# Layer statistics of the node rows moved from the node network into the first edge sums, in a graph network kernel

### What is the reference?

```python
edge_index = jnp.stack([src, dst])
h = jnp.maximum(_layernorm(x, axis=-1), 0.0)
# _L0_gnn_ref(h, edge_index, W1, b1, W2, b2):
agg = jax.ops.segment_sum(h[col], row, num_segments=h.shape[0])
out = agg + h
x = x + jnp.maximum(out @ W1 + b1, 0.0) @ W2 + b2
```

### What was edited?

In `first_sums` SyncE also loads node tiles of `x`, four per body (`PER`), into a part of the buffer `flags`, and VectorE takes their `bn_stats` in two halves (`node_stats`), one between the two parts of what was `front`, one ahead of `find(2)`. The results of all 98 tiles are kept; behind the loop means and variances of all of them are made at once, `Ln` and `Exp` too. The load of `flags` waits until that is done. In `first_mlp` the statistics, the moments and ScalarE's `rstd` step fall out; the centring and the scaling read `means` and `rstds`. `...` marks what is left out of the diff.

```diff
@@ -36,6 +36,9 @@
 CP = 125
 CHAIN = CP * NB
 CC = CHAIN // 2
+BN = P * NB
+BLK = FULL + 1
+PER = -(-BLK // BODIES)
...
+        means = sb("means", [P, BLK * NB])
+        rstds = sb("rstds", [P, BLK * NB])
...
+        at = v["ZEROS"] + PER * NB * F
+        XS = flags[:, v["ZEROS"]:at].rearrange("p (q g f) -> p q g f", q=PER, g=NB)
+        xst = flags[:, at:at + BLK * NB * 6].rearrange("p (t c) -> p t c", c=6)
+        xdf = sb("ns_df", [P, BLK * NB])
+        xm2 = sb("ns_m2", [P, BLK * NB])
...
+        def node_tiles(b, h):
+
+            for q in range(h * PER // 2, (h + 1) * PER // 2):
+                if not isinstance(b.i, int) or b.i * PER + q < BLK:
+                    tail = isinstance(b.i, int) and b.i * PER + q == FULL
+                    yield q, b.i * PER + q, TAIL if tail else P
...
@@ -789,14 +810,21 @@
                     sp.dma_start(ean[:, b.u].rearrange("p (k a) f -> p a k f", a=2)[:, a],
                                  ea_d[bass.ds(lo, GRP), :].rearrange("(k p) f -> p k f", p=P)).then_inc(ea_in[b.u], 16)
 
+            def load_rows(b):
+                for h in (0, 1):
+                    sp.wait_ge(s[f"seen{h}"], b.prev)
+                    for q, tile, n in node_tiles(b, h):
+                        sp.dma_start(XS[0:n, q], x[bass.ds(tile * BN, n * NB), :].rearrange("(p g) f -> p g f", g=NB)).then_inc(xs_in[q], 16)
+
             def store_e(b):
                 for l in range(L):
                     sp.wait_ge(s[f"e2_{l}"], b.now)
                     sp.dma_start(e_d[bass.ds(b.i + l * BODIES, 1)].rearrange("o p c -> (o p) c"), E2[:, l, :]).then_inc(e_out[l], 16)
 
-            staged(sp, BODIES, (1, load), (0, store_e))
+            staged(sp, BODIES, (1, load), (0, load_rows), (0, store_e))
             sp.wait_ge(flags_out, 16)
             sp.wait_ge(agg_zeroed, 16 * CLEARS)
+            sp.wait_ge(ns_var, 1)
             fv = flag_d.rearrange("(o a b c) -> o a b c", o=1, a=2, c=GRP)
             for a in (0, 1):
                 sp.dma_start(flags[a * F:(a + 1) * F, :].rearrange("p (b c) -> p b c", c=GRP),
...
@@ -890,6 +918,11 @@
 
             staged(act, BODIES, (0, back), (1, eat_set), (1, e_first(0)), (1, e_first(1)), (1, e_first(2)), (1, e_first(3)), (1, rstd),
                    (1, e_second(0)), (1, e_second(1)), (1, e_first(4)), (1, e_second(2)), (1, e_second(3)), (1, e_second(4)))
+            act.wait_ge(ns_var, 1)
+            nc.scalar.activation(xm2[:], xdf[:], ACT.Ln, bias=epsc[:, 0:1]).then_inc(ns_log, 1)
+            act.wait_ge(ns_log, 1)
+            nc.scalar.activation(rstds[:], xm2[:], ACT.Exp, scale=-0.5).then_inc(ns_log, 1)
+            act.wait_ge(ns_log, 2)
 
         @block.vector
         def _(dve):
...
@@ -998,6 +1032,20 @@
                 nc.vector.scalar_tensor_tensor(first[:], cnt[:], 0.5, okm[:], ALU.is_lt, ALU.mult).then_inc(s["firsts"], 1)
                 dve.wait_ge(s["firsts"], b.now)
                 nc.vector.tensor_tensor(rel[:], away[:], first[:], ALU.mult).then_inc(s["rels"], 1)
+
+            def node_stats(h):
+
+                def step(b):
+                    for q, tile, n in node_tiles(b, h):
+                        dve.wait_ge(xs_in[q], b.value("xs_in", (b.i + 1) * 16))
+                        at = tile * NB
+                        for g in range(NB):
+                            nc.vector.bn_stats(xst[0:n, bass.ds(at + g, 1), :].rearrange("p o c -> p (o c)"), XS[0:n, q, g, :])
+                    dve.drain()
+                    dve.sem_inc(s[f"seen{h}"], 1)
+                return step
+
+            def front_add(b):
                 dve.wait_ge(s["rels"], b.now)
                 dve.wait_ge(s["added"], b.older)
                 nc.vector.tensor_tensor(addi[:, b.u, :], rel[:], spare[:], ALU.add).then_inc(s["addrs"], 1)
...
@@ -1033,11 +1081,16 @@
                 return step
 
             dve.wait_ge(places_set, 1)
-            staged(dve, BODIES, (1, front), (0, find(0)), (0, find(1)), (0, find(2)), (1, passed_tiles))
+            staged(dve, BODIES, (1, front), (0, node_stats(0)), (1, front_add), (0, find(0)), (0, find(1)), (0, node_stats(1)), (0, find(2)), (1, passed_tiles))
             dve.wait_ge(s["found2"], BODIES + CREDIT)
             for r in range(3):
                 dve.wait_ge(s[f"counted{r}"], BODIES + CREDIT)
 
+            nc.vector.tensor_tensor(means[:], xst[:, :, 1], xst[:, :, 4], ALU.add)
+            nc.vector.tensor_tensor(xdf[:], xst[:, :, 1], xst[:, :, 4], ALU.subtract)
+            link(nc.vector.tensor_tensor(xm2[:], xst[:, :, 2], xst[:, :, 5], ALU.add))
+            link(nc.vector.scalar_tensor_tensor(xdf[:], xdf[:], 0.25, xdf[:], ALU.mult, ALU.mult))
+            nc.vector.scalar_tensor_tensor(xdf[:], xm2[:], 1.0 / F, xdf[:], ALU.mult, ALU.add).then_inc(ns_var, 1)
             link(nc.vector.tensor_tensor(BA[:], BA[:], WS[:], ALU.add))
             link(nc.vector.scalar_tensor_tensor(okall[:], WS[:], 0.0, okall[:], ALU.is_gt, ALU.mult))
             link(nc.vector.scalar_tensor_tensor(BA[:], BA[:], -float(FAR), okall[:], ALU.add, ALU.mult))
...
@@ -1174,11 +1226,11 @@
         OT = sb("fm_OT", [P, 512])
         R = sb("fm_R", [P, 2, 512])
         Y = sb("fm_Y", [P, 2, NB, F])
-        t = norm_tiles(sb, NB, "fm")
+        ctr = sb("fm_ctr", [P, NB, F])
 
         x_in = [sem(f"x_in{w}") for w in range(4)]
         y_out = [sem("y_out0"), sem("y_out1")]
-        body_sems = NORM_SEMS + ("act_in", "with_sums", "turned", "turned_set", "hidden", "hidden_set", "mlp", "out_set", "natural", "sum_set")
+        body_sems = ("centred", "act_in", "with_sums", "turned", "turned_set", "hidden", "hidden_set", "mlp", "out_set", "natural", "sum_set")
         s = {k: sem(k) for k in body_sems}
         yclear = sem("yclear")
 
...
@@ -1225,15 +1277,13 @@
             def front(b):
                 n = nparts(b)
                 dve.wait_ge(x_in[b.w], b.in4(2))
-                norm_stats(nc, dve, t, s, b, X[:, b.w], 0, NB, n).then_inc(s["stats"], 1)
-                norm_moments(nc, dve, t, s, b, NB, n)
-                nc.vector.scalar_tensor_tensor(t["ctr"][0:n], over(t["tw"][0:n], F), -0.5, X[0:n, b.w], ALU.mult, ALU.add).then_inc(s["centred"], 1)
+                mean = means[0:n, bass.ds(b.i * NB, NB)]
+                nc.vector.scalar_tensor_tensor(ctr[0:n], over(mean, F), -0.5, X[0:n, b.w], ALU.mult, ALU.add).then_inc(s["centred"], 1)
 
             def relu_norm(b):
                 n = nparts(b)
                 dve.wait_ge(s["centred"], b.now)
-                dve.wait_ge(s["rstd"], b.now)
-                nc.vector.scalar_tensor_tensor(H[0:n], t["ctr"][0:n], 0.0, over(t["rs"][0:n], F), ALU.max, ALU.mult).then_inc(s["act_in"], 1)
+                nc.vector.scalar_tensor_tensor(H[0:n], ctr[0:n], 0.0, over(rstds[0:n, bass.ds(b.i * NB, NB)], F), ALU.max, ALU.mult).then_inc(s["act_in"], 1)
 
             def add_sums(b):
                 n = nparts(b)
...
@@ -1254,9 +1304,6 @@
         def _(act):
             nc.scalar.preload_act_table_set(ACT_SET)
 
-            def rstd(b):
-                norm_rstd(nc, act, t, s, b, NB, epsc, nparts(b))
-
             def turned(b):
                 n = nparts(b)
                 act.wait_ge(s["turned"], b.now)
...
@@ -1276,7 +1323,7 @@
                 act.wait_ge(s["natural"], b.prev)
                 nc.scalar.activation(OT[:, 0:4 * n], PS[2][:, 0:4 * n], ACT.Identity, bias=b20[:, 0:1]).then_inc(s["out_set"], 1)
 
-            staged(act, BLK, (1, turned), (0, out_turned), (2, rstd), (1, back))
+            staged(act, BLK, (1, turned), (0, out_turned), (1, back))
 
         @block.tensor
         def _(pe):
...
```

More of the change, by code:

```diff
@@ L518, in first_sums @@
     flip, ones, crossc = (v[k] for k in ("flip", "ones", "crossc"))
+    means, rstds = v["means"], v["rstds"]
     rhs, rcross, rlast, wrow, coefc = (v[k] for k in ("rhs", "rcross", "rlast", "wrow", "coefc"))
@@ L591, in first_sums @@
         ea_in = [sem("ea_in0"), sem("ea_in1")]
+        xs_in = [sem(f"xs_in{q}") for q in range(PER)]
+        ns_var, ns_log = sem("ns_var"), sem("ns_log")
         e_out = [sem(f"e_out{l}") for l in range(L)]
@@ L597, in first_sums @@
         body_sems = NORM_SEMS + ("sc_set", "eqs", "cnts", "oks", "firsts", "rels", "addrs", "act_in", "selected", "summed",
-                                 "ea_turned", "eat_set", "copied", "added", "over", "sp_set") + E_SEMS + tuple(
+                                 "ea_turned", "eat_set", "copied", "added", "over", "sp_set", "seen0", "seen1") + E_SEMS + tuple(
                                      f"{k}{r}" for r in range(3) for k in ("search", "hits", "found", "counted"))
@@ L903, in _ @@
             nc.vector.memset(G[:], 0.0).then_inc(g_clear, 1)
+            nc.vector.memset(xst[:, FULL * NB:BLK * NB, :], 0.0)
             dve.wait_ge(raw_in, 16 * 10)
@@ L1160, in first_mlp @@
     x, agg_d, x1_d = (v[k] for k in ("x", "agg_d", "x1_d"))
-    ident, epsc, w10, w20, b10, b20 = (v[k] for k in ("ident", "epsc", "w10", "w20", "b10", "b20"))
```

(4 more changed lines are left out.)

### What did one profiled run look like?

How to read it: one execution, slowest core, us unless ns; L and a number is a source line. 1 busy time by engine, 2 the same in 40 slices (tenths; PEclk the granted TensorE clock), 3 DMA queues, 4 the chain that set the end, 5 groups by cost and what they waited for, 6 DMA issues and landing times.

```text
span 4057.6 us, 56700 instructions
## 1 busy us (share of the span) xinstructions
PE 2545.5 (63%) x11786; PEld 1284.3 (32%) x11786; DVE 2538.2 (63%) x10962; ACT 2055.8 (51%) x5418; POOL 2063.2 (51%) x2017
## 2 busy tenths in 40 slices
PE   3777777717777266666657777577757777433332
PEld 2343443402222123332323433334424444211111
DVE  3444454429999366666658888588858888422322
ACT  0322222216656267676647777577757777322221
POOL 1577777610000576666235453554425444377776
PEclk9988888859999567666679898799879889665665
DMA  7444444434555233233223332333332333212210
GB/s 294 118 91 88 86 97 82 103 88 172 175 172 175 87 89 104 88 95 102 84 85 112 111 111 79 91 112 112 110 91 79 111 111 99 87 52 64 65 55 24
DMA packets 267872, 421.30 MB, mean 104 GB/s; under 512 B 109621, under 2 KB 120217, under 8 KB 265410
## 3 DMA queue, kind: packets, MB, share of 16 engines
q1 hardware_dynamic: 173862, 349.69, 26.5%
q0 software_dynamic: 80000, 36.56, 6.6%
q10 hardware_dynamic: 13808, 33.23, 2.1%
HBM read 242.38 MB, written 202.86 MB: 110 GB/s over the span
## 4 chain that ended last, share of the span: by engine, by line
PE 19%; DVE 17%; ACT 14%; issue 10%; DMA 3%; POOL 3%; DVEq 0%; ACTq 0%; POOLq 0%; SPq 0%
PE bank L1581 4%; PE banks L1625 4%; PE bank L1583 3%; ACT ly_ST L1702 3%; DVE ly_t_st L1849 3%; DVE ly_ON L1923 3%; ACT ly_SQ L1742 3%; ACT ly_HB L1690 2%; ACT ly_NS L1721 2%; ACT ly_NS L1713 2%; DVE ly_t_st L1844 2%; DVE ly_WT L1895 2%; POOL ly_ST L1518 2%; DMA ly_ST<-st_d,ly_gi 2%; PE banks L1634 1%
## 5 line engine op out<-in xcount | busy, mean ns | idle before, releaser
L1518 POOL DMA_INDIRECT ly_ST<-st_d,ly_gi x800 | 860.5, 1076 | 666.8 <-DMA ly_ST<-st_d 349.5
L1625 PE MATMUL banks<-rhs,ly_TT 64*125 64x320 f32 x1600 | 408.4, 589 | 365.6 <-ACT ly_SQ L1742 345.2
L1505 POOL DMA_INDIRECT ly_X<-x_d,ly_gi x400 | 414.2, 1036 | 131.8 <-issue 122.2
L829 POOL DMA_INDIRECT agg_d<-fs_sums,fs_addi x200 | 330.4, 1652 | 192.2 <-DMA agg_d<-fs_sums,fs_addi 73.4
L1895 DVE TENSOR_REDUCE ly_WT<-ly_SQ 125x10 f32<-125x640 f32 x400 | 325.0, 813 | 84.6 <-ACT ly_SQ L1742 83.1
L1742 ACT ACTIVATE ly_SQ<-banks 125x640 f32<-125x640 f32 x400 | 279.1, 698 | 106.3 <-PE banks L1625 98.1
L1625 PEld LDWEIGHTS banks<-rhs,ly_TT 64*125 64x125 f32 x1600 | 153.7, 222 | 565.8 <-issue 563.4
L1555 PE MATMUL bank<-ident,ly_ST 128*128 128x128 f32 x500 | 91.8, 314 | 350.8 <-DMA ly_ST<-st_d,ly_gi 326.7
L1849 DVE BATCH_NORM_STATS2 ly_t_st<-bank 128x6 f32<-128x64 f32 x1000 | 142.0, 212 | 247.6 <-PE bank L1604 247.6
L1498 POOL COPY ly_gi<-srci 128x8 int32 (+1 forms) x25 | 5.1, 205 | 549.5 <-DVE ly_SS L1785 488.0
L835 POOL DMA_INDIRECT fs_G<-in_x_dram,fs_gi x200 | 219.2, 1096 | 61.6 <-issue 50.9
(11 more groups left out here) (346 smaller groups left out, 6620.0 us busy)
## 6 DMA issues: line engine op xcount, KB each, us to landing
ly_ST<-st_d SPq DMA_DIRECT2D x100, 512.0 KB, 5.6
st_d<-ly_NS SPq DMA_DIRECT2D x77, 512.0 KB, 6.3
e_d<-fs_E SPq DMA_DIRECT2D x125, 256.0 KB, 2.1
ly_E<-e_d SPq DMA_DIRECT2D x125, 256.0 KB, 8.3
st_d<-ly_NS SPq DMA_DIRECT2D x25, 1024.0 KB, 7.8
out_dram<-ly_ON SPq DMA_DIRECT2D x102, 250.0 KB
x_d<-fm_Y SPq DMA_DIRECT2D x99, 256.0 KB, 2.0
agg_d<-flags ACTq DMA_DIRECT2D x16, 1566.5 KB, 30.5
```

The lines of the kernel that those rows point to most:

```text
L829: pool.indirect_dma_start(out=agg_d, out_offset=bass.IndirectOffsetOnAxis(ap=addi[:, b.u, k:k + 1], axis=0), in_=sums[:, b.u, k, :], in_of ...
L1505: pool.indirect_dma_start(out=X1[:, b.w, k, :], out_offset=None, in_=x1_d, in_offset=bass.IndirectOffsetOnAxis(ap=gi[:, b.w, k:k + 1], axi ...
L1518: pool.indirect_dma_start(out=ST[:, b.w, k, :], out_offset=None, in_=st_rows, in_offset=bass.IndirectOffsetOnAxis(ap=gi[:, b.w, k:k + 1], ...
L1625: last = nc.tensor.matmul(NODE[a][0:CP, 0:LEAD], TT[a * F:(a + 1) * F, b.w, q * CP:(q + 1) * CP], rhs[a * F:(a + 1) * F, :], start=True, s ...
```

### What were the times without the change?

| | busy us | share of the span |
|---|---|---|
| TensorE matmul (PE) | 2545.5 | 63% |
| VectorE (DVE) | 2538.2 | 63% |
| ScalarE (ACT) | 2055.8 | 51% |
| GpSimd (POOL) | 2063.2 | 51% |

### What did the forecast say?

VectorE was taken to bound the node network, and after the change a ring of TensorE and ScalarE. The terms -100 + 12 + 7 = -81 us gave 3980 us, expected between 3940 and 4030 us.

### What happened to the run time?

New time over old: 0.9757, so faster.

The changed kernel takes 3962.04 us (median of 4 runs, 3956.33 to 3970.82) against 4061.7 us (4 runs, 4048.84 to 4074.16): ratio 0.9757, 95% interval 0.9721 to 0.9793. The profiled execution took 3964.38 us.

A forecast was written before the change was run, and what follows sets the result against it.

The forecast's parts named there:

- VectorE bounds the node network, at 4.50 us a body: Node network before the change: VectorE is busy 141.65 of 150 us, 33.4 bodies of 4.50 us each.
- a ring of TensorE and ScalarE: Node network after the change: second product 1.08, next first product 1.13, clipping 1.10 us and handing over, 3.45 to 3.5 us.
- the 0.15 us that it estimated for handing over: Node network: estimated time for handing over between TensorE's products and ScalarE's clipping, 0.15 us within 3.45 to 3.5 us.
- the traffic rising to about 225 GB/s: Node network: loads rise from 174 GB/s to about 225 GB/s, which the rows do not show this stage sustaining.
- The statistics fit into VectorE's idle time in the first sums: First sums: 784 statistics, 108 us of VectorE, 4.4 us per body, go into idle time; GpSimd keeps the pace.
- The loads cost the scattered sums 12 us: First sums: the added 25.6 MB share the DMA engines; GpSimd's wait may grow half a microsecond per body, some 12 us.
- The moments add 7 us behind the loop: Behind the first sums' loop: seven chained operations on 784 columns add about 7 us.
- The largest term: Node network: 98 bodies gain about 1.0 us each, 100 us in all.
- the two costs: First sums and behind their loop: 12 us for GpSimd's wait for the scattered sums, 7 us for the moments.

### Why was the prediction right, and where two of its steps were not?

The kernel became faster by 99.7 us in the medians (4061.7 to 3962.04 us), and by 94.8 us between the two profiled executions. The main cause is the node network: from its first to its last result (VectorE's last operation of a body) it takes 346.2 us in place of 438.3, 92.1 us less. VectorE filled the body before (141.65 of 150 us), and the statistics and moments that left it took 1.79 us of each; the body became 0.95 us shorter, as another bound came up. With only the network's part of the change the kernel took 3955.05 us against 4056.84. With only the eight statistics of each body put back into the network, the network grew by 40.3 us, and the bodies in which VectorE met no wait took 3.81 us there, 0.71 less than before, about the 0.69 us that the moments had taken. The moments were not put back by themselves.

- "VectorE bounds the node network, at 4.50 us a body": right; it was 4.52 us from result to result.
- "Then a ring of TensorE and ScalarE (two products and a clipping that wait for one another in turn) holds the body at 3.45 to 3.5 us": wrong in the mechanism, near in size. The body is 3.57 us, and what holds it is the buffers: a result frees one, SyncE issues the store and two loads, the centring waits for the later load, and the result two bodies on comes 7.12 us after the first. VectorE now idles 0.67 us per body there. With the later load waited for only where it is used, the network took 18.9 us less and the body fell to 3.37 us, below the predicted ring, with TensorE busy 146.38 of 150 us. That ring's three operations take 3.31 us by the prediction's own numbers, so of the 0.15 us that it estimated for handing over at most 0.06 is left. The prediction had the traffic rising to about 225 GB/s and did not ask when a load is issued; it rose to 220 GB/s, and the median landing of the sums' load stayed at 2.9 us, so it is the place of the load in the ring and not the bandwidth.
- "The statistics fit into VectorE's idle time in the first sums": right. VectorE's wait for GpSimd fell from 94.2 to 54.8 us in 500 and did not vanish; its idle time at the search of edge positions, where the other half sits, fell from 108.4 to 66.8. With seven eighths of the statistics left out the stretch was no shorter (734.6 us). The Trainium skill (Perfetto Trace Analysis, Optimization Strategy) says that where the most contended engine differs between regimes, interleaving the regimes can help; this trace agrees: 784 statistics moved to a stage that GpSimd paces, for 92.1 us against single microseconds.
- "The loads cost the scattered sums 12 us": right in sign, and of the order: +5.5 us between the two traces, +9 us between the means of six traces with the loads and two without. That it is the loads is likely but not shown more closely, as these stretches differ by 13 us among kernels with the same loads.
- "The moments add 7 us behind the loop": wrong. VectorE ends them at about 822 us and ScalarE its two steps at 824, while GpSimd adds until 865 us; from the last add to the first result it is 35.3 us, 37.4 before. They lie off the path.
- Not foreseen: 10.9 us less in the three middle layers, 1413.0 to 1402.1 us, whose code is not touched. Before, 12 bodies there began with a wait of 2.8 us on VectorE, in each of which a packet of the instruction queue is loaded; after, none. With 76 one-column memsets that moved VectorE's later code, 12 such waits of 4.6 us came back, the middle layers took 1433.3 us and the kernel 3989.28 us. The part of the change in the first sums alone had them too, 4.7 us each, and took 4095.2 us against 4056.84. So where the code lies can cost these layers 31 us. That it gave the 10.9 us is not shown: with waits of about that length these layers took 1399.1 to 1413.0 us in three traces, that of the kernel before among them, and without any 1392.7 to 1402.1 us in three others, and the two ranges overlap.

The terms were -100, +12 and +7 us; the traces have -92.1, +5.5 and -2.1 us, and -6.8 us behind the network that no term held. The largest term was 8 us too large, the two costs together 16 us too high, and 6.8 us came unforeseen. So the errors partly cancelled: together they make 14 us, with -81 us forecast and -94.8 in the traces.

### What carries over to other kernels?

When an engine fills a stage, move what does not depend on that stage to one that another engine paces, and look there at who ends the receiving engine's waits: as long as another engine still did, the work cost single microseconds here. For what the relieved stage falls to, follow the buffers too: which result lets the next load be issued, how long it takes to land, and how many bodies lie between; waiting for each load only where it is used was worth another 18.9 us here. And compare stages, not only totals: a change of code length can shift loops far from the edit, here by 31 us in three layers, more than many a small edit is worth.

### What did the runs show of the hardware that was not expected?

The head of VectorE's loop over the bodies of the middle layers waits or not by where its code lies. In the three traces without such waits these three layers take 1392.7 to 1402.1 us; in three with 12 waits of 2.6 to 2.9 us on average, 1399.1 to 1413.0 us; in two with 12 waits of 4.6 to 4.7 us, 1433.3 and 1433.4 us. Every wait of the middle group (2.5 to 3.3 us) holds one packet of the instruction queue and every wait of the last (4.4 to 5.0 us) two; in the traces without waits that queue is empty for some 300 us of each layer. The Trainium skill (Runtime: NRT & Kernel Launch, Instruction fetch mechanics) says that a taken branch to code outside the part that the engine holds has to wait until it is fetched. The traces agree: the waits stand at the first instruction of the loop, 4 times in a layer, with a load from the instruction queue inside each, and 76 more instructions ahead of the loop bring them on. An "issue" wait at a loop's first instruction is thus worth holding against the instruction queue.
